# First expert mixture: next pair's rows turned between the two products, four weight buffers, and a join of engines in place of the block boundary between the layers

**Profile.** One profiled execution on the slowest core, in us unless ns is written; L12 is line 12 of the kernel. 1 busy time (PEld: TensorE's weight loads), 2 busy tenths in 40 slices (PEclk: granted clock), 3 DMA queues, 4 the chain that ended last, 5 costly groups with the idle time before them and its releaser, 6 DMA issues.

```text
span 730.0 us, 15935 instructions
## 1 busy us (share of the span) xinstructions
PE 586.2 (80%) x4993; PEld 509.7 (70%) x4993; DVE 477.6 (65%) x1573; ACT 365.2 (50%) x899; POOL 331.2 (45%) x368
## 2 busy tenths in 40 slices
PE   6779999999963666622998970499999999999993
PEld 5557777777642555522887750399999999999993
DVE  4835788888966977743799983083755738457461
ACT  4447888888851134421443332173562826537260
POOL 3510244544544425540247776605645555455504
PEclk9969999999995989985999985599999999999997
DMA  8996011000000346633648720415526254362402
GB/s 294 349 388 260 25 46 42 21 6 11 13 12 10 100 116 175 198 117 116 230 137 129 128 60 15 131 59 95 167 42 160 54 144 153 42 165 50 95 8 29
DMA packets 55876, 80.19 MB, mean 110 GB/s; under 512 B 14503, under 2 KB 44419, under 8 KB 53777
## 3 DMA queue, kind: packets, MB, share of 16 engines
q1 hardware_dynamic: 41744, 62.41, 28.4%
q0 software_dynamic: 14080, 17.15, 11.5%
HBM read 44.03 MB, written 42.32 MB: 118 GB/s over the span
## 4 chain that ended last, share of the span: by engine, by line
PE 38%; issue 4%; DVE 4%; DMA 4%; POOL 3%; ACT 0%; SPq 0%; POOLq 0%; DVEq 0%
PE psum L1648 16%; PE psum L1624 16%; DMA la_ac<-shares 3%; PE psum L1248 2%; PE psum L1663 2%; POOL table L1506 1%; PE psum L1261 1%; DMA table<-la_pay,la_to 1%; POOL m_x L1591 1%; PE psum L1641 1%; DVE la_statsa L1319 0%; DVE la_ac L1431 0%; DVE residual L1445 0%; POOL out L1602 0%; PE psum L1216 0%
## 5 line engine op out<-in xcount | busy, mean ns | idle before, releaser
L1602 POOL DMA_INDIRECT out<-m_yw,m_slots x48 | 73.6, 1533 | 94.1 <-DVE m_yw L1758 82.2
L827 POOL DMA_INDIRECT rows<-ha_row,ha_to x64 | 64.1, 1001 | 80.7 <-DVE ha_row L717 61.1
L1648 PE MATMUL psum<-m_w2h,m_hh 128*128 128x256 f32 x320 | 92.4, 289 | 0.0
L1648 PE MATMUL psum<-m_w2h,m_hl 128*128 128x256 f32 x320 | 90.2, 282 | 0.0
L1648 PE MATMUL psum<-m_w2l,m_hh 128*128 128x256 f32 x320 | 90.0, 281 | 0.0
L570 ACT ACTIVATE ha_probs<-psum,ha_shift 128x128 f32<-128x128 f32 x256 | 73.9, 384 | 12.7 <-DVE ha_shift L642 12.4
L1766 DVE TENSOR_TENSOR m_hl<-m_hf,m_hh 128x644 fp32r<-128x644 f32 x64 | 53.1, 829 | 39.3 <-ACT m_hh L1712 37.4
L1591 POOL DMA_INDIRECT m_x<-z,m_slots x48 | 56.4, 1176 | 46.5 <-DMA m_slots<-table 34.0
L1706 ACT ACTIVATE m_hf<-psum 128x644 f32<-128x644 f32 x64 | 45.1, 705 | 64.3 <-PE psum L1624 64.3
L642 DVE TENSOR_REDUCE ha_shift<-psum 128x4 f32<-128x512 f32 x64 | 43.4, 685 | 33.2 <-PE psum L450 33.2
L1648 PEld LDWEIGHTS psum<-m_w2h,m_hh 128*128 128x128 f32 x320 | 60.6, 189 | 1.5 <-DVE m_hl L1766 1.4
(11 more groups left out here) (274 smaller groups left out, 1552.8 us busy)
## 6 DMA issues: line engine op xcount, KB each, us to landing
raw<-in_w SPq DMA_DIRECT2D x16, 1024.0 KB, 5.0
rows<-zeros SPq DMA_DIRECT2D x4, 2176.0 KB, 19.0
shares<-zeros SPq DMA_DIRECT2D x4, 2048.0 KB, 17.1
la_ac<-shares SPq DMA_DIRECT2D x16, 512.0 KB, 4.6
m_x<-rows SPq DMA_DIRECT2D x20, 272.0 KB, 3.2
m_raw<-in_moe SPq DMA_DIRECT2D x20, 192.0 KB, 2.4
z<-la_z SPq DMA_DIRECT2D x16, 128.0 KB
out<-la_base SPq DMA_DIRECT2D x16, 128.0 KB, 5.4
```

The lines of the kernel that those rows point to most:

```text
L827: pool.indirect_dma_start(out=k.rows0, out_offset=bass.IndirectOffsetOnAxis(ap=to[:, c_.par, n:n + 1], axis=0), in_=row[:, c_.par], in_off ...
L1602: pool.indirect_dma_start(out=k.out, out_offset=bass.IndirectOffsetOnAxis(ap=slots[0:n, c_.par, c, 0:1], axis=0), in_=yw[0:n, c, :], in_of ...
L1648: mm = pe.matmul(bank[B_Y + c % 2][0:n, 0:D], part[:, f, c * P:c * P + n], w[:, f], start=f == 0 and j == 0, stop=f == FC1 - 1 and j == 2)
```

**Timings so far.**

| what | before |
|---|---|
| time, median of 3 runs | 732.16 us (731.79 to 732.41) |
| profiled execution | 731.97 us, span 730.0 us |
| busy, whole span | PE 80%, DVE 65%, ACT 50%, POOL 45% |
| 276 to 318 us (six pairs of the loop) | PE 28.18, DVE 32.60, ACT 19.94, POOL 23.02 us busy of 42.00; granted clock 1.00 |
| 322 to 334 us (between the layers) | PE 0.00, DVE 0.06, ACT 0.21, POOL 0.14 us busy of 12.00; granted clock 0.53 |
| second reduction of the expert list, L1082 on DVE | 1.21 us |

**Computes.**

```python
def _L0_ffn_ref(x, gate_w, bias, W1, W3, W2, sw1, sw3, sw2):
    D = 256; I = 128; E = 32; K = 4; T = 2 * 512
    C = 2 * T * K // E                        # 256 rows per expert
    X = x.reshape(-1, D)
    scores = jax.nn.sigmoid((X @ gate_w.T).astype(jnp.float32))
    _, idx = jax.lax.top_k(scores + bias[None, :], K)
    ...
    h = jax.nn.silu(jnp.einsum('ecd,edi->eci', xe, W1)) * jnp.einsum('ecd,edi->eci', xe, W3)
    ye = jnp.einsum('eci,eid->ecd', h, W2)
    yrows = ye[eid, posc] * gflat[:, None]
    out = yrows.reshape(-1, K, D).sum(axis=1)
    out = out + jax.nn.silu(X @ sw1.T) * (X @ sw3.T) @ sw2.T
    return out.reshape(x.shape)
```

**Change tried.** In the expert loop TensorE transposes the next pair's rows between the hidden and the output products. ScalarE rounds the hidden values (`hh`, in the shared part too) and rounds the next rows before it scales the outputs. VectorE takes the remainder of the next rows, then casts the next weights, into four buffers instead of two. The wait for free output banks is written once, offset by `Y0`. The second list of experts is a copy of the first. Both layers stand in one block: engines meet at `m0_done` (a drain and an increment each), and GpSimd clears the first phases' semaphores at the start of its part of the mixture. GpSimd's part of the mixture moves behind VectorE's in the text; left out below where it was removed.

```diff
--- before.py
+++ after.py
...
             self.made[name] = self.nc.alloc_semaphore(name + self.half)
         return self.made[name]
 
-    def clear(self):
-
-        self.nc.clear_and_free_semaphores(list(self.made.values()))
-        self.nc.all_engine_barrier()
-        self.made, self.half = {}, "_2"
+    def clear(self, names):
+
+        self.nc.clear_and_free_semaphores([self.made.pop(n) for n in names])
+        self.half = "_2"
 
 
 class Tile:
...
 
 
     nc, S = k.nc, k.S
+
+    past = [n for n in S.made if n != "ha_done" and not n.startswith("settled")]
     TURN, SC = 4, CAP0 // P
     SG = 512 // P
     with nullcontext(k.tiles) as ctx:
...
         mine, found = sb("mine", [P, TURN, SC, 2 * K0], F32), sb("found", [P, TURN, SC, 2], F32)
         target = sb("target", [P, TURN, SC], U32)
         x = sb("x", [P, TURN, SC, ROW], F32)
-        raw, wts = sb("raw", [P, 2, 3 * D], BF16), sb("wts", [P, 2, 3 * D], F32R)
+        raw, wts = sb("raw", [P, 2, 3 * D], BF16), sb("wts", [P, TURN, 3 * D], F32R)
         xh, xl = sb("xh", [P, 2, KD, CAP0], F32R), sb("xl", [P, 2, KD, CAP0], F32R)
         sg, hf = sb("sg", [P, 2, CAP0], F32), sb("hf", [P, 2, CAP0], F32)
         hh, hl = sb("hh", [P, 2, CAP0], F32R), sb("hl", [P, 2, CAP0], F32R)
         yw = sb("yw", [P, TURN, SC, D], F32)
         B_X, B_H, B_Y, B_C = 0, 2, 4, 7
+
+        Y0 = 2 * SC
         rows_of = k.rows0.rearrange("(e c p) w -> e p c w", e=E0, p=P)
         top_e = E0 - 1
         block = k.block
...
 
             for par in range(2):
                 sp.wait_ge(S(f"r0_scattered{par}"), 16 * K0 * TILES // 2)
+            sp.sem_inc(S("sp_past"), 1)
             sp.wait_ge(S("m0_listed"), 2)
             count = sp.value_load(turns[0:1, 0:1], min_val=1, max_val=E0 // TURN)
 
...
             for v in range(TURN):
                 sp.wait_ge(S(f"m0_x{v}"), (count + 1) * 16)
                 settle(sp, S("settled_sp"))
-
...
         @block.tensor
         def _(pe):
...
                         pe.wait_ge(S("m0_xl"), m + 1)
                         for n in range(2):
                             for j, (part, d) in enumerate((a, b) for a in (xh, xl) for b in range(KD)):
-                                mm = pe.matmul(bank[B_H + u][:, n * CAP0:(n + 1) * CAP0], w13(wts[:, u], n, d), part[:, u, d],
+                                mm = pe.matmul(bank[B_H + u][:, n * CAP0:(n + 1) * CAP0], w13(wts[:, v], n, d), part[:, u, d],
                                                start=j == 0, stop=j == 2 * KD - 1)
                         mm.then_inc(S("m0_h"), 1)
-                    if pair:
-
-                        pe.wait_ge(S("m0_y_weighted"), (i * TURN + 2) * SC)
+
+                    for m, u, v in both:
+                        turn((v + 2) % TURN, u, i + (v + 2) // TURN)
+                    pe.wait_ge(S("m0_y_weighted"), (i * TURN + 2 * pair) * SC + Y0)
                     for m, u, v in both:
                         pe.wait_ge(S("m0_hl"), m + 1)
                         for c in range(SC):
                             for part, first in ((hh, True), (hl, False)):
                                 mm = pe.matmul(bank[B_Y + u][:, c * D:(c + 1) * D], part[:, u, c * P:(c + 1) * P],
-                                               wts[:, u, 2 * D:3 * D], start=first, stop=not first)
+                                               wts[:, v, 2 * D:3 * D], start=first, stop=not first)
                         mm.then_inc(S("m0_y"), 1)
-                    for m, u, v in both:
-                        turn((v + 2) % TURN, u, i + (v + 2) // TURN)
-                pe.wait_ge(S("m0_y_weighted"), (i * TURN + TURN) * SC)
 
         @block.scalar
         def _(act):
...
                 if g >= 2:
                     act.wait_ge(S("m0s_hf"), g - 1)
                 act.activation(sgs[:, g % 2], bank[2 * (g % 2)][:], ACT.Silu).then_inc(S("m0s_sg"), 1)
-
+                act.wait_ge(S("m0s_hf"), g + 1)
+                if g >= 2:
+                    act.wait_ge(S("m0s_y"), 2 * (g - 1))
+                act.copy(hhs[:, g % 2], hfs[:, g % 2]).then_inc(S("m0s_hh"), 1)
+
+            act.sem_inc(S("m0_y_weighted"), Y0)
             act.wait_ge(S("m0_listed"), 2)
             count = act.value_load(turns[0:1, 0:1], min_val=1, max_val=E0 // TURN)
 
...
                         act.wait_ge(S("m0_h"), m + 1)
                         act.activation(sg[:, u], bank[B_H + u][:, 0:CAP0], ACT.Silu).then_inc(S("m0_sg"), 1)
                     for m, u, v in both:
+                        act.wait_ge(S("m0_hf"), m + 1)
+                        act.copy(hh[:, u], hf[:, u]).then_inc(S("m0_hh"), 1)
+                    for m, u, v in both:
+                        upper(m + 2, u)
+                    for m, u, v in both:
                         act.wait_ge(S("m0_y"), m + 1)
                         act.wait_ge(S("m0_target"), m + 1)
                         act.wait_ge(S(f"m0_stored{v}"), (i + 1) * 16 * SC)
                         for c in range(SC):
                             act.activation(yw[:, v, c], bank[B_Y + u][:, c * D:(c + 1) * D], ACT.Copy,
                                            scale=found[:, v, c, 0:1]).then_inc(S("m0_y_weighted"), 1)
-                    for m, u, v in both:
-                        upper(m + 2, u)
 
         @block.vector
         def _(dve):
...
                 dve.wait_ge(S("m0_list_steps"), n)
 
             dve.memset(order[:], 0).then_inc(S("m0_order_set"), 1)
-            dve.memset(order_f[:], 0.0).then_inc(S("m0_order_set"), 1)
             dve.memset(tsh[:], 0.0).then_inc(S("m0_order_set"), 1)
-            dve.wait_ge(S("m0_order_set"), 3)
+            dve.wait_ge(S("m0_order_set"), 2)
             dve.wait_ge(S("m0_counted"), 1)
             chain(dve.tensor_scalar(active[:], bank[B_C][:, 0:E0], 0.0, None, ALU.is_gt), 1)
             chain(dve.tensor_tensor_scan(upto[:], active[:], tsh[:], 0.0, ALU.add, ALU.add), 2)
...
             chain(dve.tensor_tensor(named[:], is_at[:], bc(k.iota_e[:].unsqueeze(1), [P, E0, E0]), ALU.mult), 9)
             with nc.allow_low_precision("numbers of experts"):
                 dve.tensor_reduce(order[:, 0:E0], named[:], AX.X, ALU.add).then_inc(S("m0_listed"), 1)
-            dve.tensor_reduce(order_f[:, 0:E0], named[:], AX.X, ALU.add).then_inc(S("m0_order_f"), 1)
+            dve.wait_ge(S("m0_listed"), 1)
+            dve.tensor_copy(order_f[:], order[:]).then_inc(S("m0_order_f"), 1)
             chain(dve.tensor_scalar(up3[:], upto[:, E0 - 1:E0], float(TURN - 1), None, ALU.add), 10)
             chain(dve.tensor_copy(up3i[:], up3[:]), 11)
             dve.tensor_scalar(turns[:], up3i[:], TURN.bit_length() - 1, None, ALU.logical_shift_right).then_inc(S("m0_listed"), 1)
...
                 if g < TILES // SG:
                     dve.wait_ge(S("m0s_sg"), g + 1)
                     dve.tensor_tensor(hfs[:, g % 2], sgs[:, g % 2], bank[2 * (g % 2) + 1][:], ALU.mult).then_inc(S("m0s_hf"), 1)
-                    dve.wait_ge(S("m0s_hf"), g + 1)
-                    dve.tensor_copy(hhs[:, g % 2], hfs[:, g % 2]).then_inc(S("m0s_hh"), 1)
                     dve.wait_ge(S("m0s_hh"), g + 1)
                     dve.tensor_tensor(hls[:, g % 2], hfs[:, g % 2], hhs[:, g % 2].bitcast(F32), ALU.subtract
                                       ).then_inc(S("m0s_hl"), 1)
...
                         dve.tensor_tensor(rows, rows, bank[4 + c][:], ALU.add).then_inc(S("m0s_added"), 1)
             dve.wait_ge(S("m0_listed"), 2)
             count = dve.value_load(turns[0:1, 0:1], min_val=1, max_val=E0 // TURN)
+
+            def cast(u, v, lap):
+                dve.wait_ge(S(f"m0_raw{u}"), lap * 16 + 16)
+                dve.tensor_copy(wts[:, v], raw[:, u]).then_inc(S("m0_cast"), 1)
             for u in range(2):
-                dve.wait_ge(S(f"m0_raw{u}"), 16)
-                dve.tensor_copy(wts[:, u], raw[:, u]).then_inc(S("m0_cast"), 1)
+                cast(u, u, 0)
 
             def lower(m, u):
                 dve.wait_ge(S("m0_xh"), m + 1)
...
                     for m, u, v in both:
                         dve.wait_ge(S("m0_sg"), m + 1)
                         dve.tensor_tensor(hf[:, u], sg[:, u], bank[B_H + u][:, CAP0:2 * CAP0], ALU.mult).then_inc(S("m0_hf"), 1)
-                        dve.wait_ge(S("m0_hf"), m + 1)
-                        dve.tensor_copy(hh[:, u], hf[:, u]).then_inc(S("m0_hh"), 1)
+                    for m, u, v in both:
                         dve.wait_ge(S("m0_hh"), m + 1)
                         dve.tensor_tensor(hl[:, u], hf[:, u], hh[:, u].bitcast(F32), ALU.subtract).then_inc(S("m0_hl"), 1)
                     for m, u, v in both:
-
-                        dve.wait_ge(S("m0_y"), m + 1)
-                        dve.wait_ge(S(f"m0_raw{u}"), (i * 2 + v // 2 + 1) * 16 + 16)
-                        dve.tensor_copy(wts[:, u], raw[:, u]).then_inc(S("m0_cast"), 1)
+                        lower(m + 2, u)
                     for m, u, v in both:
```

(54 more changed lines are left out.)

**Estimate beforehand.** The prediction took the expert loop to be bound by dependencies over TensorE, ScalarE and VectorE, not by one busy engine. Its terms, 5.2 - 1.1 + 0.3 + 1.4 = 5.8 us gained, gave 726.4 us, range 719.5 to 730 us.

**Effect.** Run time went down by 1.6%.

The changed kernel takes 719.89 us (median of 4 runs, 719.36 to 720.37) against 732.28 us (4 runs, 731.79 to 733.43): ratio 0.9838, 95% interval 0.982 to 0.9855, so 12.4 us less.

The account below looks back on a forecast made before the run.

Parts of the forecast that it names:

- the new join keeps a drain there: Seam between the layers: its length is GpSimd's 8.56 us drain, which stays; only clear and barrier go, 1.4 us.
- If the earlier drain leaves less for the second one: Seam between the layers: up to 8 us more go; the low end of the range allows for most of that.
- 7 x 0.75 = 5.2 us: Expert loop: gain over seven intervals between pairs of experts, each pair going from 7.04 us to 6.3 us.
- 6.3 us a pair: Expert loop: estimated time of a pair, its steps laid end to end in the new order, against 7.04 us before.
- The weights cast behind both remainders: Expert loop: next hidden product still waits for a 0.56 us cast, behind two remainders of 0.69 us each on VectorE.
- The last pair giving back 1.1: End of the expert loop: output scaling behind the 1.07 us row rounding, ahead of serial stores, loses 1.1 us.
- The shared part's net gain of 0.3: Before the loop: dropping the second reduction saves 1.2 us, slower handover to ScalarE takes most back, 0.3 us net.
- Barrier and clear, counted at 1.4 us: Seam between the layers: the barrier and clear behind GpSimd's drain go, 332.3 to 333.7, saving 1.4 us.
- The other side: Drain of 8.6 us at 245 us delays first pairs some 4 us, pairs stay at 7 us: 734 us; slower 0.08.

**Why the prediction found both places and sized one of them wrong.**

The forecast was 726.4 us, a gain of 5.8; the kernel took 719.89 us, a gain of 12.4. The range, 719.5 to 730 us, held the time near its low end. The direction was right, the size was less than half of what came.

**The main cause of the outcome.** Two separate gains. The seam between the layers fell from 12.61 to 5.80 us (last store to first load of `shares`), of which 5.2 us are GpSimd's drain, 8.56 before and 3.33 after, and 1.6 us the rest, nearly all of it the barrier and the clear. The seven intervals between pairs fell from 51.09 to 45.98 us. Each part built alone gave its share: with the new loop and the old seam the kernel took 0.9925 of the time before, with the new seam and the old loop 0.99, with both 0.9838. The drain was shorter because GpSimd's early clear, at 243 us, had already done away with what its 64 row scatters had left; that this clear did it is concluded from kernels without it, in which the same drain took 8.56 us, and from one with a drain in its place.

**The step that failed: "the new join keeps a drain there", counted at its old length.** The prediction took the drain's 8.56 us for a fixed price of the place and counted 1.4 us for the seam. The term was the seam's, 1.4 us in the sum and 6.8 measured. The drain is still there, but in this mixture its length followed what GpSimd had issued since it was last drained or cleared. A second drain added to the old kernel right ahead of the one at the block's end took the full 8.56 us, and the one behind it 40 ns, with the time unchanged (ratio 1.0). One drain added to the old kernel at 243 us took 5.29 us and left 3.33 us for the seam, and the kernel took 0.9919 of its time with block, barrier and clear untouched. The change's early clear stands at that spot and left the same 3.33 us. The prediction named this very case ("If the earlier drain leaves less for the second one") and kept it for the low end of the range. What it could have asked of the trace before is that GpSimd issued 96 indirect transfers (L827, L950) without a drain between its drain at 36.4 us and the one at the seam, while the drain at 36.4, with none ahead of it, took 41 ns.

It is also not a wait for the stores. GpSimd's wait for the last of them to land (L954) was over at 323.4 us, ahead of the drain's start at 323.7; from the kernel before, the queue's lines:

```profile
L954 POOLq EVENT_SEMAPHORE  x2: 17/30/43, 321.2 to 323.4; - x2
```

The Trainium skill's page "Perfetto Trace Analysis", section "Sequencer-only Instruction (DRAIN, etc)", says that the record of such an instruction covers its execution and not the semaphore wait ahead of it; by that the 8.56 us are the drain's own. The trace agrees: the wait for the stores has a record of 43 ns only, where it ended. The Trainium skill's same page, section "DMA Instruction — SWDGE (GPSIMD)", says that a GpSimd transfer's record ends when its descriptors are written, not when the data has moved. Here the last store's record ended at 318.05 us (317.07 + 0.98), 1.3 us before GpSimd's wait for landings passed at 319.3, which agrees: the end of the last record is not the end of the stores.

**The loop: right in sum, not in shape.** The forecast was 7 x 0.75 = 5.2 us, from 6.3 us a pair; measured, 5.1 us. But no pair took 6.3 us. Three of the seven intervals ran at 5.82 to 5.95 us, better than estimated, and three at 6.73 to 7.20 us (the first, partly at the lower clock, went from 8.44 to 7.36). The better ones show roundings and remainders of the two experts overlapping where the estimate had laid them end to end: the row roundings ran from 284.57 to 285.64 us and the remainders from 285.18. The slower ones hold a wait that the prediction did not have: VectorE's choices wait for a store of the turn before to land (1.59, 1.79 and 1.40 us, one in each slow interval), and stand ahead of the next gate product. Two errors of opposite sign cancelled.

**The small terms.** The weights cast behind both remainders as the last wait of the hidden product: so read (PE waits for it, 7.1 us in seven waits). The last pair giving back 1.1: 0.8. The shared part's net gain of 0.3: the loop began 0.2 us later instead. The gain was there when the weight loads of the last group's output products began, at 254.64 us where it had been 255.18. Then TensorE, which had just been idle 1.93 us, ran these products at the lower of its two clock levels, 0.50 granted (1.2 GHz); before it had been idle 1.74 us there and had full clock, 2.4 GHz. Busy time by stretch (us and count by engine, PEclk, DMA share, GB/s), after and then before:

```profile
254.60:256.60 2.00, 1.93 (x8) 1.78 (x8) 1.21 (x2) 0.00 (x0) 0.00 (x0) 0.50 0.00 0
```

```profile
254.60:256.60 2.00, 1.25 (x8) 1.06 (x8) 1.72 (x4) 0.00 (x0) 0.00 (x0) 1.00 0.00 0
```

Barrier and clear, counted at 1.4 us: 1.5.

**The other side** (a long drain at 245 us, late zero fills, pairs held at 7 us: 734 us) did not come. In the changed kernel the drains at 243 us took 0.15 us at most, and the fills began at 245.9 us where they had begun at 245.4. Even a drain of 5.29 us put there into the old kernel, with which GpSimd was done at 248.1 us, ahead of the fills, still left a gain. Pairs were held near 7 us, but only every other one, and by the choices, not by the output scaling.

**What to carry to other kernels.**

Ask of a long GpSimd drain what transfers the engine has issued since the last one: here 8.56 us could be paid in part where the engine was idle, by one drain (ratio 0.9919), and where all stores had been waited for, the drain at the join could be left out (5.80 us of gap down to 2.48) without a longer drain later. Price a fixed-looking term at a seam by what stands before it, not by where it stands, and compare it with the same instruction elsewhere in the trace. When work is moved earlier, look through the waits of the instructions in front of the engine's next critical one: small bookkeeping that waits for a store can hold up a whole pair.

**What the runs showed of the hardware.**

- GpSimd's drain took 8,558 ns behind 64 row scatters, 8 fills and 32 stores, 104 transfers, the same to the nanosecond in three kernels; 5,287 ns behind the 64 row scatters; 3,327 to 3,332 ns behind the 8 fills and 32 stores; 41 ns behind small vector work alone (36.4 us). The first drain of the kernel, at 2.2 us with no transfer ahead of it, took 2.31 us: it ended with the engine's own setup work, whose last record ends at 4.48.
- Those three come to 82 to 83 ns a transfer (8,558 / 104, 5,287 / 64, 3,332 / 40), but the rule does not carry to the second layer: the drain at the kernel's end took 5,287 ns behind 128 indirect transfers, 41 ns each. It took 5,292 ns there too when the join's drain was left out and the first layer's 8 fills and 32 stores stood ahead as well. What a drain works off is not shown.
- The three drains within the clear took 0.06 to 0.15 us behind the same 64 scatters that cost a separate drain 5.29 us.
